# A gated Mamba-2 block with routed experts: expert words read ahead of the tile loop, one conv unit ahead of the cumulative sums, silus spread over tiles, another order in the last chunk

## The chip, the cores and the metric

The kernel runs on one core of a Trainium2 chip. TensorE (PE in the profile) multiplies matrices, VectorE (DVE) and GpSimd (POOL) do elementwise work, ScalarE (ACT) evaluates functions such as exp and silu, and SyncE (SP) issues most of the DMA transfers. Each engine runs its own instruction stream in order, and the streams meet only at semaphores, which this kernel sets and waits for by hand. The metric is the device time of one execution in microseconds (us).

## The reference, cut to what matters

The input x has 16 sequences of 512 tokens with 256 channels. Two branches work on a layernorm of x, and the output joins them:

```python
xn = _layernorm(x)
# branch 1, Mamba-2: in_proj, conv of 4 taps, chunked scan, gate, rms norm, out_proj
zxbcdt = norm(xn) @ in_proj_w.T
dt = softplus(zxbcdt[..., -8:] + dt_bias)
xBC = silu(conv(xBC) + conv_b)
a_cum = cumsum(a_c, -1)                     # per chunk of 128 tokens
Y_diag = einsum('bcln,bcsn,bhcls,bcshp->bclhp', Cc, Bc, Lmat, Xc)
Y_off = einsum('bcln,bchpn,bhcl->bclhp', Cc, prev, exp(a_cum))
y = rms(((Y_diag + Y_off) + D * xs) * silu(z)) * rms_w
s = xn + y @ out_proj_w.T
# branch 2: one of 8 experts for each token
idx = argmax(xn @ sign(tile_sigs).T)
g = silu(xn @ W[idx] + b[idx])
return x + s * g
```

## The kernel before, in words

The program has three stages, and every engine has a hand-written stream for each.

The **first pass and setup** normalizes all tokens, stores transposed copies of them, scores the experts and scatters the token rows into tiles sorted by expert. After it, TensorE computes the first sequence's projections: `x_in(0, 0, u, True)` makes conv unit u of six in one of two banks (units 0 to 3 are x, 4 and 5 are B and C), `z_in` one of four gate units. For each conv unit ScalarE writes the first tap (`tap_zero`) and VectorE adds three more (`conv`); a unit's bank comes free when its last tap is done (`conv_step`). Between them lies the softplus of dt on VectorE (L986 to L995, with a reciprocal at L987), then on TensorE the cumulative sums (`cs_mm`, L1271), which ScalarE copies (`cs_copied`) and TensorE transposes (L1276), and a split of the result on VectorE (L1003 to L1008). Also in there, VectorE makes two small tables from the counts of tokens per expert: `tb`, the block of each tile, and `te`, the expert numbers of eight tiles packed into one word.

The **tile stage** runs 72 tiles of 128 tokens through their experts' weights, in nine groups of FG = 8. SP loads a tile (`ffn_x`, L328) eight tiles ahead, when the transposes of the tile eight before have been done, and stores the gate rows of two tiles at a time (L352) after their silu. TensorE transposes tile n + 2 (L1291) and then multiplies tile n (L1308, L1311); ScalarE and VectorE split the transposed tile into a high and a low half (L680, L1016), and ScalarE takes the silu of the product (L690). For each group TensorE reads the group's word of `te` into a register (L1296) and takes the weights' address from its bits. The first and last group are written out, the seven between are a hardware loop.

The **main stage** runs the scan over 16 sequences of four chunks. In chunk c of sequence s (n = 4s + c) TensorE does the state's part of Y (L1397), the Y matmuls of the eight heads (L1404), `x_by_token` (transposes of the next chunk's x, L1322), `decay` (L1336), the new state (L1419), `CB` (L1349, L1350), and beside them the next sequence's conv and gate units (`x_in` L1246, `z_in` L1251) and the chunk before's `square_sums` (L1375) and `out_proj` (L1383). ScalarE copies the transposed x (L699), exponentiates the decays (L695), writes D·x into the bank of Y (L713), squares, taps, and in chunk 2 takes the silu of the next sequence's six conv units in two instructions, `silu_x` (L645) and `silu_BC` (L649). VectorE makes Xdt (L1040), the mask product (`Em`, L1030), Y (L1112, L1118), the state S (L1129, L1132), three taps of two conv units in each of chunks 0 to 2 (L976) and `over_rms` (`fo`, L1091), which reads the result of `out_proj`. The order of the work is the order in which these calls are written.

## Time and profile before

| | |
|---|---|
| time, median of 3 runs | 869.57 us (868.23 to 871.34) |
| the profiled execution | 870.51 us, of which the trace spans 868.5 us |
| busy share of the span | PE 85%, DVE 77%, ACT 68%, POOL 52% |
| chain that ended last | PE 50%, ACT 20%, DVE 15%, issue 6%, DMA 4% |

A busy share is an average over stages with different limits. The chain is followed back from the last instruction, at each step to what released it. "Issue" is time in which an engine waited for nothing that the profile shows.

### The profile page before, as it was taken

The page shows a single profiled execution, that of the slowest core. Times are in us where ns is not written, and L with a number is a line of the kernel's source. Part 1 is how long each engine was busy: PE and PEld are TensorE (multiplying, and loading weights), DVE is VectorE, ACT ScalarE, POOL GpSimd, SP SyncE. Part 2 cuts the span into 40 slices and gives each one's busy share as a digit, 9 for nine tenths or more (in the row PEclk, how much of TensorE's full clock was granted, in tenths as well). Part 3 has the DMA queues.
Part 4 walks back from the last instruction along what each step waited for, and adds up shares of the span by engine and source line. Part 5 has one row for each costly group of instructions (what it writes and reads, how often), then busy time and mean ns, then how long its engine had stood idle before and what let it go on. Part 6 is the DMA issues. An engine that isn't in the chain of part 4 may idle for free.

```text
span 868.5 us, 17069 instructions
## 1 busy us (share of the span) xinstructions
PE 737.5 (85%) x5002; PEld 509.5 (59%) x5003; DVE 670.2 (77%) x1291; ACT 592.9 (68%) x1126; POOL 448.1 (52%) x543
## 2 busy tenths in 40 slices
PE   4565455688989999999999999999999999999983
PEld 2564422466766666666666666666666666666663
DVE  4999876733349798888979888897988889798862
ACT  5686732555566968778686876868687686877741
POOL 6386777310024545555454555645465464546553
PEclk9555566799999999999999999999999999999998
DMA  6875462587662050414224051432505133150410
GB/s 183 309 267 215 166 247 103 159 262 229 215 179 68 27 129 21 137 44 117 70 78 130 18 136 47 113 73 75 132 16 136 53 107 84 65 137 13 113 37 24
DMA packets 76806, 102.79 MB, mean 118 GB/s; under 512 B 10553, under 2 KB 60033, under 8 KB 76769
## 3 DMA queue, kind: packets, MB, share of 16 engines
q1 hardware_dynamic: 68593, 82.72, 32.1%
q0 software_dynamic: 7072, 18.83, 7.0%
q10 hardware_dynamic: 1104, 0.79, 0.3%
q8 instruction: 19, 0.31, 0.1%
q14 instruction: 18, 0.15, 0.1%
HBM read 64.94 MB, written 37.36 MB: 118 GB/s over the span
## 4 chain that ended last, share of the span: by engine, by line
PE 50%; ACT 20%; DVE 15%; issue 6%; DMA 4%; POOL 2%; SPq 2%; ACTq 0%; DVEq 0%; POOLq 0%
PE bank L1383 9%; PE bank L1251 9%; PE bank L1246 7%; PE bank L1404 6%; ACT Em L695 4%; ACT xc L645 4%; PE bank L1397 3%; PE bank L1322 3%; ACT L695 2%; ACT L645 2%; DMA ffn_x<-sorted_scratch 2%; DVE xc L976 2%; ACT xsT L699 2%; PE bankL L1311 2%; PE bank L1311 2%
## 5 line engine op out<-in xcount | busy, mean ns | idle before, releaser
L976 DVE SCALAR_TENSOR_TENSOR xc<-bank,conv_w_scaled,xc 128x511 f32<-128x511 f32 (+2 forms) x288 | 213.9, 743 | 33.5 <-ACT xc L634 29.9
L544 POOL TENSOR_TENSOR y<-y,sz 128x512 f32<-128x512 f32 x48 | 61.2, 1275 | 174.0 <-DVE y L1112 173.9
L1246 PE MATMUL bank<-xT,w_in 128*128 128x512 f16 x576 | 143.3, 386 | 4.2 <-DVE xc L976 3.2
L1383 PE MATMUL bank<-w_out,y 128*128 128x256 f32 x512 | 122.5, 382 | 5.1 <-DVE BT L1035 4.5
L699 ACT ACTIVATE xsT<-bank 128x512 f32<-128x512 f32 x64 | 37.9, 593 | 110.2 <-PE bank L1322 110.1
L1383 PEld LDWEIGHTS bank<-w_out,y 128*128 128x128 f32 x512 | 97.2, 191 | 24.3 <-DVE BT L1035 5.3
L1246 PEld LDWEIGHTS bank<-xT,w_in 128*128 128x128 f16 x576 | 56.9, 99 | 68.8 <-issue 9.6
L634 ACT ACTIVATE xc<-bank,conv_bias_all,conv_w_scaled 128x512 f32<-128x512 f32 x96 | 74.2, 774 | 28.2 <-PE bank L1246 28.0
L1251 PE MATMUL bank<-xT,w_in 128*128 128x512 f16 x372 | 90.4, 379 | 2.6 <-DVE S L1132 1.8
L1030 DVE SCALAR_TENSOR_TENSOR Em<-Em,bank 128x1024 f32<-128x1024 f32 x64 | 77.6, 1212 | 9.3 <-ACT Em L695 9.3
L713 ACT ACTIVATE bank<-xc,D_by_channel 128x128 f32<-128x128 f32 x256 | 79.1, 365 | 0.0
L519 POOL DMA_INDIRECT gin<-gate_scratch,gidx x64 | 63.6, 993 | 27.3 <-issue 15.2
L452 POOL DMA_INDIRECT sorted_scratch<-xn_all,pos_all x64 | 65.7, 1027 | 18.6 <-issue 18.0
L500 POOL TENSOR_TENSOR Xw<-xsT,w_all 128x512 f32<-128x512 f32 x48 | 50.1, 1044 | 48.1 <-ACT xsT L699 48.1
L1016 DVE TENSOR_TENSOR ffn_xT<-bank,ffn_xT 128x256 f16<-128x256 f32 x72 | 30.4, 424 | 55.7 <-ACT ffn_xT L680 55.7
L1404 PE MATMUL bank<-Em,Xdt 128*64 128x128 f32 x1024 | 70.0, 279 | 2.2 <-DVE Xdt L1040 2.2
L1082 DVE TENSOR_REDUCE ysq_sums<-ysq 128x128 f32<-128x512 f32 x64 | 66.7, 1042 | 2.3 <-ACT ysq L748 2.3
L695 ACT ACTIVATE Em<-bankL 128x1024 f32<-128x1024 f32 x64 | 65.2, 1019 | 0.4 <-PE bankL L1336 0.3
L1224 PE MATMUL bank<-ident,x1g 128*128 128x128 f32 x128 | 29.2, 399 | 41.7 <-DVE x1g L920 40.4
L1404 PEld LDWEIGHTS bank<-Em,Xdt 128*64 128x64 f32 x1024 | 54.6, 136 | 13.4 <-issue 5.0
L1040 DVE TENSOR_TENSOR Xdt<-bank,dt_all 128x512 f32<-128x512 f32 x64 | 43.8, 684 | 20.7 <-ACT xsT L699 20.6
L1251 PEld LDWEIGHTS bank<-xT,w_in 128*128 128x128 f16 x372 | 35.5, 107 | 33.9 <-DVE S L1132 3.8
(232 smaller groups left out, 1608.5 us busy)
## 6 DMA issues: line engine op xcount, KB each, us to landing
ea_by_channel<-ea_scratch SPq DMA_DIRECT2D x30, 512.0 KB, 7.9
ffn_x<-sorted_scratch SPq DMA_DIRECT2D x72, 128.0 KB, 2.4
gate_scratch<-ffn_gate SPq DMA_DIRECT2D x36, 256.0 KB, 2.6
xT_scratch<-xTs SPq DMA_DIRECT2D x16, 512.0 KB, 3.3
xT<-xT_scratch SPq DMA_DIRECT2D x16, 512.0 KB, 9.9
out<-ob SPq DMA_DIRECT2D x16, 512.0 KB, 10.7
xg<-in_L_attn_x SPq DMA_DIRECT2D x15, 512.0 KB, 4.6
xin<-in_L_attn_x SPq DMA_DIRECT2D x15, 512.0 KB, 3.5
```

Of the source, the lines that this page charges most:

```text
L452: pool.indirect_dma_start(out=sorted_d, out_offset=bass.IndirectOffsetOnAxis(ap=pos_all[:, n:n + 1], axis=0), in_=xn_all[:, n, :], in_offs ...
L519: pool.indirect_dma_start(out=gin[:, b, c, :], out_offset=None, in_=gate_d, in_offset=bass.IndirectOffsetOnAxis(ap=gidx[:, b, c:c + 1], ax ...
L634: act.activation(xc[:, b, u, :], bank[u % 2][:, :], ACT.Identity, bias=cbx[:, u:u + 1], scale=cws[:, u, TAPS - 1:TAPS]).then_inc(tap0, 1)
L695: act.activation(Em[:, c % 2, :, :].rearrange("p h (f l) -> p f h l", f=2), bankL[:, :].rearrange("p (f h l) -> p f h l", f=2, h=H), ACT.E ...
L713: last = act.activation(bank[4][:, k * P:(k + 1) * P], xc[:, b, k, c * P:(c + 1) * P], ACT.Copy, scale=D_ch[:, k:k + 1])
L976: nc.vector.scalar_tensor_tensor(xc[:, b, u, tap:], bank[u % 2][:, 0:SEQ - tap], cws[:, u, TAPS - 1 - tap:TAPS - tap], xc[:, b, u, tap:], ...
L1030: nc.vector.scalar_tensor_tensor(Em[:, c % 2, :, :], Em[:, c % 2, :, :], 1.0, bank[3][:, 0:P].unsqueeze(1).to_broadcast([P, H, P]), ALU.mi ...
L1082: nc.vector.tensor_reduce(ysh[:, c % 2, :], ysq[:, :].rearrange("p (k t) -> p t k", t=P), AX.X, ALU.add).then_inc(half_ready, 1)
L1246: last = mm(bank[u % 2][:, :], wz[:, w, k, DI + u * P:DI + (u + 1) * P], xT[:, b, a, k, :], start=(i == 0), stop=(i == 3 * KT - 1))
L1251: last = mm(o, wz[:, w, k, m * P:(m + 1) * P], xT[:, b, a, k, :], start=(i == 0), stop=(i == 3 * KT - 1))
L1383: last = mm(bank[3][:, 2 * P:], y[:, c, k, :], wo[:, k, :], start=(k == 0), stop=(k == ZT - 1))
L1404: last = mm(bank[4][64 * (h % 2):64 * (h % 2) + 64, (h // 2) * P:(h // 2 + 1) * P], Xdt[:, c % 2, h * HD:(h + 1) * HD], Em[:, c % 2, h, :] ...
```

## The change

There are five edits. VectorE does the first two operations of the softplus's second half (add 2, reciprocal) before it waits for the small matmul (`rows_mm`) of the tile tables. Conv unit 2 is computed and tapped ahead of the cumulative sums, and unit 3 ahead of their transposes. The first sequence's silus are no longer two instructions ahead of the tiles, but six pieces of 512 columns behind the silus of tiles 2 to 7. TensorE reads all nine expert words ahead of the first tile, and the loop over the seven groups is written out. In the main stage `z_in` stands ahead of `square_sums`, and in the last chunk of a sequence `out_proj` stands right behind the Y matmuls.

```diff
@@ scalar
             act.sem_inc(sz_ready, 1)
+            tap_zero(0, 0, 2)
             act.wait_ge(cs_mm, 1)
...
-            for u in range(2, 5):
+            for u in range(3, 5):
                 tap_zero(0, 0, u)
...
-            silu_x(0, 0)
-            silu_BC(0, 0)
...
                     act.activation(gt[:, r, :], f_out(r), ACT.Silu, scale=1.0 / WS).then_inc(fsilu, 1)
+                    if first and 1 < r < FG:
+
+                        u = r - 2
+                        if u == 0:
+                            act.wait_ge(corrected, 2)
+                        last = act.activation(xc[:, 0, u, :], xc[:, 0, u, :], ACT.Silu)
+                        if u == ZT - 1:
+                            last.then_inc(xs_ready, 1)
+                        if u == XT - 1:
+                            last.then_inc(xc_ready, 1)
@@ vector
             nc.vector.tensor_reduce(tcol[0:FT, :], tmask[0:FT, :, :], AX.X, ALU.add).then_inc(cols_ready, 1)
+            dve.wait_ge(softexp_out, 1)
+            link(nc.vector.tensor_scalar(t[2][:, :], t[1][:, :], 2.0, None, ALU.add))
+            link(nc.vector.reciprocal(t[2][:, :], t[2][:, :]))
             dve.wait_ge(rows_mm, 1)
...
             conv(0, 0, 0, (1, 2, 3))
-            dve.wait_ge(softexp_out, 1)
-            link(nc.vector.tensor_scalar(t[2][:, :], t[1][:, :], 2.0, None, ALU.add))
-            link(nc.vector.reciprocal(t[2][:, :], t[2][:, :]))
@@ tensor
                 z_in(0, 0, k, z_bank0(k))
+            x_in(0, 0, 2, True)
             pe.wait_ge(tb_ready, 1)
...
             last.then_inc(cs_mm, 1)
-            x_in(0, 0, 2, True)
+            x_in(0, 0, 3, True)
             pe.wait_ge(cs_copied, 1)
...
-            for u in range(3, XT):
+            for u in range(4, XT):
...
+            expert_words = [nc.tensor.value_load(te[0:1, q:q + 1], min_val=0, max_val=E ** FG - 1) for q in range(FT // FG)]
+
             def experts(q, more, first):
 
-                word = nc.tensor.value_load(te[0:1, bass.ds(q, 1)], min_val=0, max_val=E ** FG - 1)
+                word = expert_words[q]
...
-            with pe.Fori(1, FT // FG - 1) as q:
+            for q in range(1, FT // FG - 1):
                 experts(q, True, False)
...
                     last.then_inc(yd_done, 1)
+                    if c == CPS - 1:
+                        pe.wait_ge(B_evac, n + 1)
+                        out_proj(n - 1, (c - 1) % CPS)
...
+                    if conv_now:
+                        if c < CPS - 1:
+                            pe.wait_ge(S_ready, 3 * s + c + 1)
+                        else:
+                            pe.wait_ge(yo_ready, 3 * s + c)
+                        z_in(s + 1, 1 - b, c, bank[5][:, :])
                     if not first_chunk(first, c):
...
                         square_sums(n - 1, (c - 1) % CPS)
-                    if conv_now:
-                        if c < CPS - 1:
-                            pe.wait_ge(S_ready, 3 * s + c + 1)
-                        else:
-                            pe.wait_ge(yo_ready, 3 * s + c)
-                        z_in(s + 1, 1 - b, c, bank[5][:, :])
...
-                    if not first_chunk(first, c):
-                        if c < CPS - 1 or more:
-                            pe.wait_ge(B_evac, n + 2)
+                    if c < CPS - 1 and not first_chunk(first, c):
+                        pe.wait_ge(B_evac, n + 2)
                         out_proj(n - 1, (c - 1) % CPS)
```

How the instructions stand is shown at two places. The first is TensorE's stream at the end of setup, from the cumulative sums on. `bank<-xT,w_in` at L1246 (L1253 after the change) is `x_in`, `bank<-t,tri` to `bank<-t,suf` are the sums, `bank<-ident,t` their transposes, `bank<-ident,ffn_x` a tile's. Before:

```order
L1271 MATMUL bank<-t,tri 128x512 [waits a_ready,z_evac,tb_ready]
L1271 MATMUL bank<-t,ones 128x512
L1271 MATMUL bank<-t,suf 128x512
L1246 MATMUL bank<-xT,w_in 128x512 [waits conv_step,xT_loaded0]
L1246 MATMUL bank<-xT,w_in 128x512 x5
L1276 MATMUL bank<-ident,t 128x128 [waits cs_copied]
...
L1291 MATMUL bank<-ident,ffn_x 128x128 [waits z_evac,conv_step,exps_done,fw_split,ft_loaded0,fb_loaded,te_ready]
```

The same place of the changed kernel, on the same engine:

```order
L1253 MATMUL bank<-xT,w_in 128x512 [waits conv_step,xT_loaded0]
L1253 MATMUL bank<-xT,w_in 128x512 x5
L1279 MATMUL bank<-t,tri 128x512 [waits a_ready,z_evac,tb_ready]
L1279 MATMUL bank<-t,ones 128x512
L1279 MATMUL bank<-t,suf 128x512
L1253 MATMUL bank<-xT,w_in 128x512 [waits conv_step,xT_loaded0]
L1253 MATMUL bank<-xT,w_in 128x512 x5
L1284 MATMUL bank<-ident,t 128x128 [waits cs_copied]
...
L1302 TENSOR_LOAD tile_expert [waits conv_step,z_evac,fw_split,exps_done,fb_loaded,te_ready]
L1302 ISA x2
L1302 TENSOR_LOAD tile_expert
```

One unit moved ahead of the sums and another took its place behind them; the waits for the last conv and the rest now stand on the first of nine reads, and the first tile's transposes come behind the ninth.

The second place is TensorE's stream in the last chunk of a sequence inside the main loop. L1404 (L1414) are the Y matmuls, L1322 (L1332) `x_by_token`, L1349 and L1350 (L1359, L1360) `CB`, L1375 (L1385) `square_sums`, L1251 (L1258) `z_in`, L1246 (L1253) `x_in`, L1383 (L1393) `out_proj`. Before:

```order
L1404 MATMUL bank<-Em,Xdt 64x128 x7
...
L1322 MATMUL bank<-ident,xc 128x128 [waits xsT_evac,xs_ready]
L1322 MATMUL bank<-ident,xc 128x128 x3
L1349 MATMUL bank<-xc 128x128 [waits fo_ready,B_evac,xc_ready]
L1350 MATMUL bank<-ident,xc 128x128
L1375 MATMUL bankL<-one_col,ysq_sums 128x1 [waits ms_ready,half_ready,exp_done]
L1251 MATMUL bank<-xT,w_in 128x512 [waits yo_ready]
L1251 MATMUL bank<-xT,w_in 128x512 x5
...
L1246 MATMUL bank<-xT,w_in 128x512 [waits conv_step]
L1246 MATMUL bank<-xT,w_in 128x512 x5
L1383 MATMUL bank<-w_out,y 128x256 [waits fo_ready,gated,B_evac]
```

The changed kernel at the same place:

```order
L1414 MATMUL bank<-Em,Xdt 64x128 x7
L1393 MATMUL bank<-w_out,y 128x256 [waits fo_ready,gated,B_evac]
L1393 MATMUL bank<-w_out,y 128x256 x3
...
L1332 MATMUL bank<-ident,xc 128x128 [waits xsT_evac,xs_ready]
L1332 MATMUL bank<-ident,xc 128x128 x3
L1359 MATMUL bank<-xc 128x128 [waits fo_ready,B_evac,xc_ready]
L1360 MATMUL bank<-ident,xc 128x128
L1258 MATMUL bank<-xT,w_in 128x512 [waits yo_ready]
L1258 MATMUL bank<-xT,w_in 128x512 x5
L1385 MATMUL bankL<-one_col,ysq_sums 128x1 [waits ms_ready,half_ready,exp_done]
```

`out_proj` moved from the end of the chunk to the place between the Y matmuls and `x_by_token`, and its wait for `fo_ready` with it; `z_in` and `square_sums` changed places.

## Rows read from the trace of the kernel before

**Rows 1.** Waits of TensorE, whole execution: us in total, times, longest.
```profile
PE bank L1322 <- ACT xc L645: 12.8, 15, 0.9
```

**Rows 2.** Timeline of TensorE, a last chunk: start, us, what, [idle before <- releaser].
```profile
400.55 1.09 PE L1404 MATMUL bank<-Em,Xdt 128*64 128x128 f32 x16
402.49 0.66 PE L1322 MATMUL bank<-ident,xc 128*128 128x128 f32 x4 [0.85 <-ACT xc L645]
403.43 0.49 PE L1349 MATMUL bank<-xc 128*128 128x128 f32 x2 [0.29 <-ACT xc L649]
...
406.60 1.89 PE L1383 MATMUL bank<-w_out,y 128*128 128x256 f32 x8
408.42 1.09 PE L1404 MATMUL bank<-Em,Xdt 128*64 128x128 f32 x16
```

**Rows 3.** Timeline of ScalarE from that chunk on.
```profile
403.29 0.58 ACT L699 ACTIVATE xsT<-bank 128x512 f32<-128x512 f32 x1
...
406.80 0.78 ACT L634 ACTIVATE xc<-bank,conv_bias_all,conv_w_scaled 128x512 f32<-128x512 f32 x1 [0.53 <-PE bank L1246]
...
410.13 0.60 ACT L699 ACTIVATE xsT<-bank 128x512 f32<-128x512 f32 x1 [0.70 <-PE bank L1322]
...
414.65 0.77 ACT L634 ACTIVATE xc<-bank,conv_bias_all,conv_w_scaled 128x512 f32<-128x512 f32 x1
...
420.38 0.60 ACT L699 ACTIVATE xsT<-bank 128x512 f32<-128x512 f32 x1 [2.96 <-PE bank L1322]
```

**Rows 4.** Timeline of VectorE from that chunk to the next sequence's last.
```profile
404.62 1.21 DVE L1030 SCALAR_TENSOR_TENSOR Em<-Em,bank 128x1024 f32<-128x1024 f32 x1
...
415.45 2.31 DVE L976 SCALAR_TENSOR_TENSOR xc<-bank,conv_w_scaled,xc 128x511 f32<-128x511 f32 x3 [0.93 <-ACT xc L634]
...
422.78 0.68 DVE L1132 TENSOR_TENSOR S<-bank,Sd 128x512 f32<-128x512 f32 x1
...
438.75 0.48 DVE L1091 SCALAR_TENSOR_TENSOR fo<-bank,rstd,xn 128x256 f32<-128x256 f32 x1
```

**Rows 5.** Waits of TensorE in the tile stage, 172 to 252 us.
```profile
PE bank L1291 <- issue: 7.0, 8, 1.1
PE bank L1291 <- DMA ffn_x<-sorted_scratch: 2.3, 3, 1.0
```

**Rows 6.** Timeline of TensorE, first tiles and the second group's start.
```profile
159.17 1.75 PE L1291 MATMUL bank<-ident,ffn_x 128*128 128x128 f32 x6 [5.84 <-issue]
162.88 0.39 PE L1308 MATMUL bank<-ffn_b,pick 128*128 x1 [1.96 <-DVE ffn_xT L1016]
...
173.15 0.43 PE L1291 MATMUL bank<-ident,ffn_x 128*128 128x128 f32 x2 [0.82 <-issue]
```

**Rows 7.** Line L1296: count, duration ns min/median/max, first and last start.
```profile
L1296 PEldq TENSOR_LOAD <-tile_expert x9: 297/454/690, 159.3 to 242.8; - x9
```

**Rows 8.** Timeline of VectorE in setup.
```profile
120.97 0.22 DVE L956 COPY tmp_te<-bank 1x72 f32<-1x72 f32 x1 [2.00 <-PE bank L1261]
...
125.49 3.35 DVE L987 RECIPROCAL t<-t 128x512 f32<-128x512 f32 x1
...
146.43 4.54 DVE L976 SCALAR_TENSOR_TENSOR xc<-bank,conv_w_scaled,xc 128x511 f32<-128x511 f32 x6 [6.90 <-ACT xc L634]
...
154.31 4.53 DVE L976 SCALAR_TENSOR_TENSOR xc<-bank,conv_w_scaled,xc 128x511 f32<-128x511 f32 x6
```

**Rows 9.** Chain that ended last, around the first tile: start, us, what.
```profile
159.06 1.90 ACT xc L645
160.96 0.94 ACT xc L649
```

**Rows 10.** Tile stage: us, busy of PE, PEld, DVE, ACT, POOL, clock, DMA share, GB/s.
```profile
173.10:251.60 78.50, 69.67 (x574) 53.30 (x575) 26.33 (x62) 42.41 (x125) 3.66 (x6) 1.00 0.73 225
```

**Rows 11.** SyncE's queue in the tile stage.
```profile
182.39 0.90 SPq L328 DMA_DIRECT2D ffn_x<-sorted_scratch  x2
...
184.58 0.90 SPq L328 DMA_DIRECT2D ffn_x<-sorted_scratch  x2
```

## The prediction

> **What bounds the kernel now.** The profiled execution took 870.51 us, of which 868.5 are the span of the trace; the median of the three timed runs is 869.57, 0.9 below the profiled one. The change touches three stages, and each has its own last wait, so I read them one by one.
>
> In the main stage (from 251.6 us on, 16 sequences of four chunks) the reader should look at the waits of TensorE: the largest is x_by_token waiting for ScalarE's silu of the next sequence, 12.8 us in 15 waits, one for each boundary between two sequences [rows 1]. The timeline of TensorE through one last chunk shows it in place [rows 2]: the Y matmuls (L1404) start at 400.55; then come 0.85 us idle, x_by_token (L1322) at 402.49, 0.29 us idle for the second silu, the C·B product (L1349) at 403.43, and last of all, at 406.60, the output projection of the chunk before (L1383). Everything else there is back to back. A sequence takes 37.88 us (the next one's x_by_token waits again, at 440.37).
>
> ScalarE [rows 3] and VectorE [rows 4] are dense in long stretches of that sequence, so TensorE cannot be sped up at will: they are the next limit.
>
> In the tile stage (the experts, about 159 to 251 us) TensorE stands still for two things: 7.0 us in 8 gaps at the starts of groups of eight tiles that no semaphore explains ("issue"), and 2.3 us in 3 waits for a tile's load [rows 5]. The 0.82 us gap at 173.15 [rows 6] is one of the eight; the read of the group's expert word (TENSOR_LOAD at L1296, nine in all), and a check of it, lie in it [rows 7].
>
> Before the first tile the chain is VectorE's: two waits of it matter, 2.00 us at 120.97 and 6.90 us at 146.43 [rows 8], and then ScalarE's two silus [rows 9].
>
> **Setup: two of VectorE's waits are filled.** The first moved piece, the add and the reciprocal (the latter 3.35 us [rows 8]), now stands in front of the wait that showed 2.00 us idle. What follows that wait comes 1.9 us later, but those operations and the first conv are short, and behind them the reciprocal is gone, so the rest of the softplus and all behind it is earlier by what was idle: -1.9 us. The second piece, x unit 2 ahead of the cumulative sums, with its tap ahead of them on ScalarE, lets conv unit 2 run inside the 6.90 us wait instead of after it. Six taps took 4.54 us [rows 8], three are 2.3: -2.3 us. x unit 3 now stands between the sums and the transposes, which wait for ScalarE's copy of the sums in any case. The last conv ended at 154.31 + 4.53 = 158.84 [rows 8]; it should end near 154.6.
>
> **Setup: nine reads at once.** They stand behind the wait for that last conv, so nothing hides them; before, the first read lay under the silus. One read took 0.297 to 0.690 us, median 0.454 [rows 7]. Lower bound: 9 x 0.297 = 2.7 us. Upper bound: nine full gaps of 0.82 = 7.4 us. These will find the engine empty, which speaks for the short end, but each is followed by its check: I take 0.55 a read, 5.0 us. The tile transposes, at 159.17 before [rows 6], then start at 154.6 + 5.0 + 0.1 = 159.7, half a microsecond later than before.
>
> The trace's reads are shorter than a rule has them: the Trainium skill, page "DMA: Bandwidth & Descriptors", section "Latency and other measured facts", gives a tensor_load a floor of about 600 ns, and the shortest here took 297 ns. By that floor nine reads would be an estimated 5.4 us before any check, and the sum at least 0.4 us worse.
>
> **Setup: silus out of the way.** Before, the two silus ran from 159.06 to 161.90 [rows 9] and the first tile matmul came at 162.88 [rows 6], 0.98 after their end. Without them the first matmul follows its own transposes (1.75 us for three tiles [rows 6], so 0.6) by 0.98: 159.7 + 1.6 = 161.3 instead of 162.88, -1.6 us for setup and first tile together. The six silu pieces then lie in tiles 2 to 7. By their old time each is 2.84 / 6 = 0.47 us. ScalarE was busy 42.41 us over the 62 tiles of the window from 173.1 to 251.6 [rows 10], 0.68 a tile; with a piece it has 1.15, where a tile takes 78.5 / 62 = 1.27 on the average. I count that as hidden; if TensorE could do a tile in 1.0, the cost would be 6 x 0.15 = 0.9 us. Nothing but the main stage's first x_by_token needs the result.
>
> **Tile stage.** The eight gaps hold 7.0 us. Where a load is late, an earlier TensorE only waits longer: three groups waited for a load [rows 5], and there I give the gap back, 3 x 0.87 = 2.6. Left: -4.4 us. Lower bound of the gain: nothing, if every load is as late as those three. Upper bound: all 7.0 and the 2.3. SP would allow that: its turn for two tiles is 184.58 - 182.39 = 2.19 us [rows 11], 31 turns are 67.9 against a window of 78.5 us [rows 10]. The loop also becomes straight code, seven groups written out. TensorE's first group is straight code already, and between 162.88 and 173.15 the timeline has no issue gap, so I price code loading at nothing.
>
> **Main stage.** The output projection moves ahead of x_by_token in each last chunk. From L1383 to the next L1404 is 408.42 - 406.60 = 1.82 us [rows 2]. The Y matmuls end 0.85 before x_by_token started, at 401.64; with 1.82 in between, x_by_token starts at 403.46, 0.97 later, finds both silus done (ScalarE is free of them at 403.29 [rows 3]) and does not wait. TensorE then does the rest of the chunk without the 0.29 and without the projection, and reaches the next Y matmuls 0.85 + 0.29 = 1.14 us earlier. TensorE alone would so give 17.1 us over 15 boundaries.
>
> But ScalarE's copy of the transposed x, at 403.29, is now about 0.86 late (x_by_token takes 0.66 [rows 2], so 403.46 + 0.66 = 404.1). Behind it ScalarE is dense but for 0.53 before the tap at 406.80 and 0.70 before the copy at 410.13 [rows 3]. These two waits are for TensorE, which is early, so they close: 1.23 - 0.86 = 0.37 earlier at the tap of 414.65. From that tap VectorE runs dense, from the conv at 415.45 (0.93 of waiting for the tap) to the state S at 422.78 [rows 4], for which z_in waits. z_in now stands ahead of the square sums, so these come behind that wait instead of inside it, at 0.1 to 0.2 us (my estimate: their waits are gone, their own matmul is one column). So about 0.2 us of gain is carried into chunk 2 and to VectorE's over_rms (fo) in the last chunk: 438.75 + 0.48 - 0.2 = 439.03 [rows 4]. That is a new wait: the moved projection needs fo, and TensorE is ready for it a few tenths before. So x_by_token of the next boundary starts at 439.03 + 0.06 + 1.82 = 440.91, and from 403.46 that is 37.45 us a sequence instead of 37.88: -0.43, fifteen times -6.5 us. Bounds: 0 (ScalarE and VectorE keep their old pace) and -17.1.
>
> **The sum.** -1.6 - 4.4 - 6.5 = -12.5 us on 870.5: 858.0 for an execution like the profiled one, 857.1 against the median.
>
> **Rivals.** (1) The wait for fo does not bind, and ScalarE's chain is looser than its rows look: the main stage gives 17.1, the whole 23.1: 846.5. For it: ScalarE has 2.96 us of idle time before the copy at 420.38 [rows 3]; against it: VectorE waited for ScalarE's tap, not for TensorE, at 415.45 [rows 4]. (2) The wait only moves: ScalarE's path sets the sequence, the main stage gives nothing: 863.6. For it: that path has only 1.23 us of slack before the tap; against it: this exceeds the 0.86. (3) The tile stage stays bound by loads, as in three of eight groups: setup and main stage alone, -8.1, 861.5. (4) Both of these: -1.6, so 868.0, and no change that can be measured (about 0.3% of this kernel, 2.6 us, is what runs can tell). (5) Slower: x_by_token is 0.97 later at each boundary and nothing is regained, because the copy, Xdt and the mask behind it come too late for the next Y matmuls. From x_by_token to those TensorE would have only 408.42 - 402.49 - 0.29 - 1.82 = 3.82 us of work [rows 2]; the path through ScalarE and VectorE took 404.62 + 1.21 - 402.49 = 3.34 to the end of the mask [rows 4]. Once it takes 0.5 us more it decides; at its worst it costs 0.97 x 15 = 14.6, less the 6.0 of the other stages: 878.2.
>
> **Numbers.** The forecast (within 5 us) has 0.50; rival (1) 0.15, (2) 0.15, (3) 0.08, (4) 0.06, (5) 0.06. Predicted: 857.1. The range 847 to 865 takes in the forecast, (2), (3) and half of (1), 0.8. Faster by over 0.3%: 0.87; within: 0.06; slower: 0.07.
>
> **What the profile after would show.** Right: no wait of x_by_token for the silu; a short wait of the projection for fo in last chunks; a sequence of 37.4 to 37.5 us; ScalarE's waits of 0.53 and 0.70 gone; no issue gaps at the groups' starts, but longer waits for ffn_x in three groups; nine TENSOR_LOADs in a row from about 154.7 on, taking 5 us; a first tile matmul near 161.3. Wrong: Y matmuls that wait for Em or Xdt at each boundary (5), a sequence of 37.9 (2) or 36.7 (1), a tile stage as long as before (3). The prediction fails most easily in the two terms that are small differences of long dense chains: the 0.43 a sequence, and which loads are late.

## The result, and the profile after

The changed kernel takes 864.56 us (median of 20 runs, 858.14 to 869.14) where the kernel before takes 869.73 (20 runs, 868.22 to 872.08): a ratio of 0.9936, 95% interval 0.9925 to 0.9948. That is 5.2 us, where 12.5 were forecast. The profiled execution took 865.63 us, its span is 863.5 instead of 868.5, and these 5.0 us divide as follows (first tile matmul and first x_by_token read from TensorE's timeline):

| stretch of the span, us | before | after | difference | forecast |
|---|---|---|---|---|
| up to the first tile matmul | 162.88 | 163.25 | +0.4 | -1.6 |
| from there to the first x_by_token | 88.58 | 87.66 | -0.9 | -4.4 |
| from there to the end | 617.06 | 612.61 | -4.4 | -6.5 |

TensorE's waits over the whole execution (total, times, longest) show what went and what came. The silu wait of [rows 1] is gone. So is the tile stage's idle time without a releaser ([rows 5], 7.0 us in 8 gaps); the 12.4 us shown here lie ahead of the first tile. But the wait for a tile's load is 10.3 us where it was 2.3, and there are two new waits in the main stage: the z unit (L1258) for the state S, 1.5 us in each first chunk, and the moved projection (L1393) for fo.

```profile
PE bank L1258 <- DVE S L1136: 21.0, 14, 1.5
PE bank L1299 <- issue: 12.4, 1, 12.4
PE bank L1299 <- DMA ffn_x<-sorted_scratch: 10.3, 5, 4.0
PE bank L1393 <- DVE fo L1098: 2.5, 10, 0.6
```

**Setup.** VectorE's timeline answers to [rows 8]: the reciprocal now runs where the 2.00 us wait was and ends 1.8 us behind the old end of that wait (122.78 against 120.97), close to the 1.9 forecast; the last conv tap ends at 153.90 + 0.75 = 154.65.

```profile
119.43 3.35 DVE L964 RECIPROCAL t<-t 128x512 f32<-128x512 f32 x1
122.82 0.22 DVE L966 COPY tmp_te<-bank 1x72 f32<-1x72 f32 x1
...
153.90 0.75 DVE L986 SCALAR_TENSOR_TENSOR xc<-bank,conv_w_scaled,xc 128x509 f32<-128x509 f32 x1
```

The line of the nine reads, with all that its instructions are (count, duration in ns, first and last start), answers to [rows 7]; TensorE's timeline behind it to [rows 6].

```profile
L1302 PEldq TENSOR_LOAD <-tile_expert x9: 297/310/560, 155.0 to 160.8; - x9
L1302 PEldq FUSED_REGOPS  x9: 146/146/165, 155.8 to 161.2; - x9
L1302 PEldq SEQ_ASSERT  x9: 18/18/28, 156.0 to 161.4; - x9
```

```profile
161.44 1.54 PE L1299 MATMUL bank<-ident,ffn_x 128*128 128x128 f32 x6 [12.44 <-issue]
163.25 0.39 PE L1318 MATMUL bank<-ffn_b,pick 128*128 x1 [0.27 <-DVE ffn_xT L1023]
```

The reads run from 155.01 to 161.38, one after the other with nothing beside them on TensorE.

**Tile stage.** TensorE's timeline has its two longest waits here:

```profile
191.92 0.69 PE L1299 MATMUL bank<-ident,ffn_x 128*128 128x128 f32 x2 [4.00 <-DMA ffn_x<-sorted_scratch]
...
211.74 0.44 PE L1299 MATMUL bank<-ident,ffn_x 128*128 128x128 f32 x2 [4.02 <-DMA ffn_x<-sorted_scratch]
```

GpSimd's timeline has the two loads of ea_by_channel (512 KB each, for the first sequence), issued 9 and 7 us ahead of the ends of these waits:

```profile
182.75 0.66 POOL L483 DMA_DIRECT2D ea_by_channel<-ea_scratch  x1 [7.30 <-ACT ffn_gate L687]
204.32 0.62 POOL L483 DMA_DIRECT2D ea_by_channel<-ea_scratch  x1 [20.91 <-ACT ffn_gate L687]
```

The view of the transfers, for 184 to 185 us (queue, count, KB each, median us from issue to landing), shows that the two tile loads issued right behind the first of them took 7.6 us to land; over the kernel before's stage the median is 2.3:

```profile
ffn_x<-sorted_scratch SPq DMA_DIRECT2D x2, 128.0 KB, 7.6
```

The kernel before has the same two transfers, and there the pair of tile loads beside the first took 6.5 us; but its TensorE never waited over 1.0 us for a load [rows 5]. New is not the late load, but that TensorE arrives earlier.

The starts of the products show what the loop had cost. The step from the last tile of a group to the first of the next was 2.17 us before, and is 0.98 now. Before (L1308), then after (L1318):

```profile
171.39 0.27 PE L1308 MATMUL bankL<-ffn_b,pick 128*128 x1
173.56 0.28 PE L1308 MATMUL bank<-ffn_b,pick 128*128 x1
...
202.68 0.27 PE L1318 MATMUL bankL<-ffn_b,pick 128*128 x1
203.66 0.27 PE L1318 MATMUL bank<-ffn_b,pick 128*128 x1
```

The eight such steps of the kernel before took 1.89 to 2.46 us, 9.9 us more than eight of 0.98; the 7.0 us of listed gaps are a part of that. Most other tiles of its loop took 1.01 to 1.06 us, where a tile now takes 0.98.

**Main stage.** TensorE's timeline from one last chunk to the next answers to [rows 2]. The projection follows the Y matmuls, x_by_token doesn't wait, and its period is 439.80 - 402.17 = 37.63 us, where it was 37.88. TensorE stands still at 411.85, for S, and is then dense to the 0.22 us before the next projection.

```profile
399.13 1.09 PE L1414 MATMUL bank<-Em,Xdt 128*64 128x128 f32 x16
400.36 1.96 PE L1393 MATMUL bank<-w_out,y 128*128 128x256 f32 x8
402.17 0.60 PE L1332 MATMUL bank<-ident,xc 128*128 128x128 f32 x4
...
411.85 1.47 PE L1258 MATMUL bank<-xT,w_in 128*128 128x512 f16 x6 [1.50 <-DVE S L1136]
...
438.00 1.96 PE L1393 MATMUL bank<-w_out,y 128*128 128x256 f32 x8 [0.22 <-DVE fo L1098]
439.80 0.60 PE L1332 MATMUL bank<-ident,xc 128*128 128x128 f32 x4
```

ScalarE [rows 3] has lost its waits of 0.53 and 0.70 and is dense from 402.80 to the tap at 412.91; the silu of three z units, 407.03 to 408.50, is in that run. VectorE [rows 4] now waits 1.01 us at 408.59 with no releaser named; the product there, y times sz, needs that silu, and starts 0.09 behind its end.

```profile
402.80 0.60 ACT L706 ACTIVATE xsT<-bank 128x512 f32<-128x512 f32 x1 [0.80 <-PE bank L1332]
...
407.03 1.47 ACT L654 ACTIVATE sz<-sz 128x1536 f32<-128x1536 f32 x1
...
412.91 0.76 ACT L634 ACTIVATE xc<-bank,conv_bias_all,conv_w_scaled 128x512 f32<-128x512 f32 x1
```

```profile
408.59 0.69 DVE L1125 TENSOR_TENSOR y<-bank,sz 128x512 f32<-128x512 f32 x1 [1.01 <-issue]
...
411.11 0.68 DVE L1136 COPY S<-bank 128x512 f32<-128x512 f32 x1
...
413.70 2.31 DVE L986 SCALAR_TENSOR_TENSOR xc<-bank,conv_w_scaled,xc 128x511 f32<-128x511 f32 x3 [0.58 <-ACT xc L634]
...
416.89 0.47 DVE L1098 SCALAR_TENSOR_TENSOR fo<-bank,rstd,xn 128x256 f32<-128x256 f32 x1
417.47 0.69 DVE L1113 TENSOR_TENSOR yo<-bank,ea_by_channel 128x512 f32<-128x512 f32 x1
...
421.24 0.68 DVE L1139 TENSOR_TENSOR S<-bank,Sd 128x512 f32<-128x512 f32 x1
...
437.38 0.47 DVE L1098 SCALAR_TENSOR_TENSOR fo<-bank,rstd,xn 128x256 f32<-128x256 f32 x1
```

### The profile page after: what moved, and what is told of

It reads as the page before. It is cut to its first block, busy times and chain, and to the rows that moved or that the text cites. A ratio compares the mean times of both kernels' runs of the same rounds, so it can differ in the third digit from the quotient of the medians.

```text
span 863.5 us, 16981 instructions
## 1 busy us (share of the span) xinstructions
PE 730.5 (85%) x5002; PEld 518.1 (60%) x5002; DVE 671.9 (78%) x1291; ACT 593.3 (69%) x1130; POOL 448.8 (52%) x543
## 4 chain that ended last, share of the span: by engine, by line
PE 46%; DVE 17%; ACT 12%; issue 11%; POOL 7%; DMA 4%; SPq 2%; DVEq 0%; ACTq 0%; POOLq 0%
PE bank L1393 10%; PE bank L1258 7%; PE bank L1253 7%; DVE xc L986 7%; POOL sorted_scratch L452 5%; PE bank L1414 4%; PE bank L1407 3%; PE bank L1332 3%; ACT Em L702 3%; DMA ffn_x<-sorted_scratch 2%; PE bank L1321 2%; ACT sz L654 2%; PE bankL L1321 2%; ACT xsT L706 2%; ACT bank L720 2%
## 5 line engine op out<-in xcount | busy, mean ns | idle before, releaser
L1253 PE MATMUL bank<-xT,w_in 128*128 128x512 f16 x576 | 142.5, 384 | 5.6 <-DVE xc L986 3.1
L1393 PE MATMUL bank<-w_out,y 128*128 128x256 f32 x512 | 124.8, 387 | 7.3 <-DVE BT L1042 3.9
L1393 PEld LDWEIGHTS bank<-w_out,y 128*128 128x128 f32 x512 | 95.0, 191 | 25.2 <-issue 6.8
L1258 PE MATMUL bank<-xT,w_in 128*128 128x512 f16 x372 | 90.7, 380 | 22.9 <-DVE S L1136 21.0
L1253 PEld LDWEIGHTS bank<-xT,w_in 128*128 128x128 f16 x576 | 57.0, 105 | 59.3 <-issue 8.0
L1258 PEld LDWEIGHTS bank<-xT,w_in 128*128 128x128 f16 x372 | 34.0, 98 | 70.8 <-DVE S L1136 27.8
L1414 PE MATMUL bank<-Em,Xdt 128*64 128x128 f32 x1024 | 70.8, 281 | 3.1 <-DVE Xdt L1047 2.2
L1231 PE MATMUL bank<-ident,x1g 128*128 128x128 f32 x128 | 31.6, 427 | 38.8 <-DVE x1g L927 38.4
L1414 PEld LDWEIGHTS bank<-Em,Xdt 128*64 128x64 f32 x1024 | 55.2, 137 | 15.4 <-issue 6.9
```

Source lines behind the costliest of these rows:

```text
L1253: last = mm(bank[u % 2][:, :], wz[:, w, k, DI + u * P:DI + (u + 1) * P], xT[:, b, a, k, :], start=(i == 0), stop=(i == 3 * KT - 1))
L1258: last = mm(o, wz[:, w, k, m * P:(m + 1) * P], xT[:, b, a, k, :], start=(i == 0), stop=(i == 3 * KT - 1))
L1393: last = mm(bank[3][:, 2 * P:], y[:, c, k, :], wo[:, k, :], start=(k == 0), stop=(k == ZT - 1))
L1414: last = mm(bank[4][64 * (h % 2):64 * (h % 2) + 64, (h // 2) * P:(h // 2 + 1) * P], Xdt[:, c % 2, h * HD:(h + 1) * HD], Em[:, c % 2, h, :] ...
```

## The experiments

Sixteen kernels, each beside runs of the kernel before on the same chip. All compute the whole. The table has the median and the ratio to the kernel before with its 95% interval, and from the profiled execution the first tile matmul, the first x_by_token, the period to the second x_by_token of a first chunk ("first"), and the usual period of the later sequences. The median is that of several executions; the other columns are of one.

A part of the column "first" is TensorE's clock. Behind a 2.16 us wait for the first sequence's Xdt the granted clock fell in some executions: over the 4.4 us from there its mean was 0.64 in the kernel before and 0.61 in the changed one, but 1.00 in e3 and e7, which are the two with 36.79 us.

| run | median us | ratio | first tile | main starts | first | period |
|---|---|---|---|---|---|---|
| before | 869.73 | 1 | 162.88 | 251.46 | 37.37 | 37.88 |
| changed | 864.56 | 0.9936 (0.9925-0.9948) | 163.25 | 250.91 | 38.36 | 37.63 |
| e1 | 865.50 | 0.9946 (0.9930-0.9962) | 163.58 | 252.81 | 38.30 | 37.62 |
| e2 | 861.69 | 0.9902 (0.9873-0.9931) | 159.88 | 250.22 | 38.27 | 37.63 |
| e3 | 866.74 | 0.9964 (0.9947-0.9980) | 162.58 | 251.72 | 36.79 | 37.62 |
| e4 | 864.72 | 0.9938 (0.9925-0.9951) | 163.39 | 251.85 | 39.17 | 37.42 |
| e5 | 860.61 | 0.9881 (0.9865-0.9898) | 159.27 | 242.72 | 42.20 | 37.62 |
| e6 | 864.43 | 0.9941 (0.9926-0.9957) | 158.50 | 238.02 | 48.82 | 37.62 |
| e7 | 860.67 | 0.9891 (0.9873-0.9909) | 159.11 | 247.61 | 36.79 | 37.62 |
| e8 | 852.68 | 0.9786 (0.9764-0.9808) | 163.22 | 255.05 | 37.56 | 36.65 |
| e9 | 863.92 | 0.9928 (0.9914-0.9942) | 159.65 | 244.00 | 45.98 | 37.62 |
| e10 | 857.59 | 0.9861 (0.9841-0.9881) | 159.72 | 235.86 | 47.57 | 37.63 |
| e11 | 855.09 | 0.9832 (0.9814-0.9849) | 163.28 | 251.15 | 38.38 | 36.95 |
| e12 | 841.55 | 0.9661 (0.9634-0.9687) | 159.29 | 235.36 | 47.45 | 36.65 |
| e13 | 836.75 | 0.9609 (0.9584-0.9635) | 159.51 | 236.99 | 40.18 | 36.65 |
| e14 | 837.94 | 0.9624 (0.9601-0.9646) | 158.65 | 233.88 | 42.96 | 36.65 |
| e15 | 835.66 | 0.9602 (0.9580-0.9623) | 160.28 | 237.84 | 38.87 | 36.65 |
| e16 | 836.35 | 0.9618 (0.9599-0.9637) | 159.18 | 236.61 | 37.57 | 36.65 |

### e1_main_alone: which part of the change pays

The kernel before, with the main-stage part of the diff alone; here its piece in the last chunk (`z_in` also stands ahead of `square_sums`).

```diff
+                    if c == CPS - 1:
+                        pe.wait_ge(B_evac, n + 1)
+                        out_proj(n - 1, (c - 1) % CPS)
```

> The kernel before with the new order of the last chunk alone (projection ahead of x_by_token, z unit ahead of the square sums); setup and tile stage as before. Theory A (the main stage gains by this order alone, and VectorE's state in the first chunk limits it): a sequence takes 37.63 us as in the changed kernel's trace, the main stage is 4.4 us shorter, the median is about 865.3 us, and the z unit of the first chunk waits about 1.5 us for the state S. Rival B (the main stage's gain came partly from the new setup, through the order in which data arrive): the gain is 2 us or less, 867.7 or more.

865.50 us, the period is 37.62, and the z unit waits 21.0 us in 14 waits for S, as in the changed kernel. Theory A. All the rest of the change together is worth the 0.9 us to 864.56, which the two intervals don't separate from nothing.

### e2_reads_early and e7_reads_in_loop: what the nine reads cost

e2 moves the reads ahead of the waits for the last conv, z units and exponentials:

```diff
             pe.wait_ge(te_ready, 1)
+            expert_words = [nc.tensor.value_load(te[0:1, q:q + 1], ...) for q in range(FT // FG)]
...
             pe.wait_ge(exps_done, 3)
-            expert_words = [nc.tensor.value_load(te[0:1, q:q + 1], ...) for q in range(FT // FG)]
```

> The changed kernel with the nine reads of expert words placed right behind the last x unit of the setup, ahead of the waits for the last conv. Theory A (the reads lie bare on the way to the first tile, since they stand behind that wait): they run from about 149 to 155.4 us, and the tile transposes start when the first tile's load lands, at 156.8 instead of 161.4: -4.7 us at the first tile. If later tiles keep their pace the median is about 860 us. Rival B (the tile stage is bound by its loads, so TensorE only waits longer): the first tile comes 4.7 us earlier, the waits for ffn_x grow by about as much, from 10.3 to about 15 us, and the median stays within 1 us of 864.6.

The first tile comes 3.4 us earlier, now held by its load alone. The main stage starts only 0.7 earlier: once the first tiles are in, TensorE waits 10.6 us for loads. The median is 2.9 us lower than the changed kernel's, between the theories; the two ratios' intervals just overlap, and the runs scatter from 858.5 to 867.0.

e7 undoes the reading ahead and keeps the rest, the straight code too:

```diff
-                word = expert_words[q]
+                word = nc.tensor.value_load(te[0:1, q:q + 1], min_val=0, max_val=E ** FG - 1)
```

> The changed kernel with one read of an expert word at the start of each group of eight tiles, as before, all else as changed (straight code, silus spread, new setup, new last chunk). Theory A (the stage is bound by tile loads, so a read costs nothing where TensorE would wait for a load anyway): the first tile comes 4.5 us earlier than the changed kernel's, the gaps of about 0.8 us are back at eight groups, the waits for ffn_x fall from 10.3 us to 6 or less, and the main stage starts at 249 to 251.5 us: median 862 to 865, no slower than the changed kernel. Rival B (TensorE's own work sets the stage, so each read counts): 8 gaps of 0.87 us less the 4.7 gained at the first tile make it 2 to 3 us slower, 867.

860.67 us: 3.9 us faster than the changed kernel. The first tile comes 4.1 us earlier, and the gaps at the groups' starts don't come back at their old size. TensorE's waits from 159 to 248 us:

```profile
PE bank L1299 <- DMA ffn_x<-sorted_scratch: 7.4, 6, 3.3
PE bank L1299 <- issue: 1.5, 4, 0.5
```

Four gaps of 0.17 to 0.54 us with the read in straight code, against eight of 0.87 on average in the loop [rows 5]. So most of a gap came with the loop (its turn, or the read's computed address) and not with the read as such. e10 below, whose TensorE waits for no load behind its first tiles, has the price of a read in straight code: the eight steps into a group take 1.24 to 1.63 us, 3.2 us in all above 0.98, or 0.40 a read. The reads ahead put 6.4 us bare on the way to the first tile and save about half of that behind it, which the wait for loads would have swallowed in part. Of the 5.1 us that e7's profiled execution is shorter, 3.3 lie ahead of the main stage, and 1.6 are its first sequence with the full clock.

### e3, e5, e6: what holds the tile stage

e3 moves the two loads of ea_by_channel behind silu 62, on the same queue:

```diff
...
+            pool.wait_ge(fsilu, 62)
             for i in range(2):
-                pool.wait_ge(fsilu, 2 * FG * (i + 1))
                 pool.dma_start(eab[64 * i:64 * (i + 1), 0, :, :], ...)
...
```

> The changed kernel with the two 512 KB loads of ea_by_channel for the first sequence, issued from GpSimd's queue, moved from silu 16 and silu 32 to silu 62 of 72, behind nearly all tile loads. Theory A (these two transfers delay the tile loads next to them): the two 4.0 us waits for ffn_x near 192 and 212 us vanish, with the half clock behind them; the main stage starts 8 to 10 us earlier, and the median is about 855.5 us. Rival B (SyncE's turn of load, word and store for two tiles sets the pace, and the waits fall where TensorE has caught up with it): the sum of the waits for ffn_x stays near 10 us, at other tiles, and the median stays within 1.5 us of 864.6.

Both 4 us waits are gone. The view of e3's transfers has the pair of tile loads issued at 184.55 and 185.12, whose like took 7.6 us in the changed kernel, and the pair issued beside the moved loads, at 235.43 and 236.00:

```profile
ffn_x<-sorted_scratch SPq DMA_DIRECT2D x2, 128.0 KB, 3.7
...
ffn_x<-sorted_scratch SPq DMA_DIRECT2D x2, 128.0 KB, 8.3
```

TensorE's timeline shows the wait that follows:

```profile
242.74 0.69 PE L1300 MATMUL bank<-ident,ffn_x 128*128 128x128 f32 x2 [4.50 <-DMA ffn_x<-sorted_scratch]
```

The place of the delay goes with the transfers, so they cause it. I had put them too early: four tile loads were still to come. The median, 866.74, is no better.

e5 puts all three 512 KB loads of the first sequence behind silu 68, with e2's early reads; e6 moves the gate stores to GpSimd's queue as well:

```diff
-                    sp.wait_ge(fsilu, n + 1)
-                    sp.dma_start(gate_d[2 * i * P:2 * (i + 1) * P, :]...
+            for i in range(34):
+                pool.wait_ge(fsilu, 2 * i + 2)
+                pool.dma_start(gate_d[2 * i * P:2 * (i + 1) * P, :]...
```

> The changed kernel with the reads early (as in the run before that had them behind the last x unit) and all three 512 KB loads of the first sequence (xin and both halves of ea_by_channel) on GpSimd's queue behind silu 68 of 72, where every tile load but the last two has been issued. Theory A (only those transfers make tile loads late): no tile load takes over 4.5 us before tile 70, the waits for ffn_x inside the stage sum to under 3 us, tiles run at 0.98 us, the main stage starts at 232 to 235 us, and the median is 844 to 848 us. Theory B (SyncE's turn of 2.19 us for two tiles, one word, two loads and a store, is the next bound): the loads land in time after their issue, but from about tile 16 on they are issued 2.19 us apart, TensorE uses up its head start and waits 7 us or more in many waits, and the main stage starts at 238 to 243 us: median 850 to 855.

> The kernel of e5_all_late with the 36 gate stores issued from GpSimd's queue, idle in this stage, instead of SyncE's; SyncE has only words and tile loads. Theory B (SyncE's turn is the bound): SyncE's turn for two tiles falls from 2.19 to about 1.6 us, the waits for ffn_x fall below 2 us, TensorE runs tiles at 0.98 us, the main stage starts at 231 to 235 us, 5 us or more before e5_all_late's, and the median is that much lower. Theory A (the transfers themselves, stores and loads together, set the pace): the main stage starts within 1.5 us of e5_all_late's.

e5: no load takes over 4.1 us, and the main stage starts at 242.72, 8.2 earlier than the changed kernel's and 7.5 earlier than that of e2, which has the same early reads, as theory B has it; TensorE still waits 5.4 us in 6 waits, for loads that SyncE issues late. Its queue there, with the turn of 202.87 - 200.69 = 2.18 us for two tiles, is that of [rows 11]:

```profile
200.69 0.90 SPq L328 DMA_DIRECT2D ffn_x<-sorted_scratch  x2
201.64 0.43 SPq L352 DMA_DIRECT2D gate_scratch<-ffn_gate  x1
202.87 0.90 SPq L328 DMA_DIRECT2D ffn_x<-sorted_scratch  x2
```

e6 takes the store out of that turn, and the main stage starts another 4.7 us earlier. It is not the 231 to 235 expected: GpSimd first waited for the constants and its loads of the cumulative sums, so the first stores were late, ScalarE waited for them, and TensorE stood 4.6 us behind it. But both gave most of it back at once: their first sequences are 4 and 10 us longer than the changed kernel's.

### e4, e8, e11: what limits a sequence of the main stage

e4 makes the state S early in the first chunk:

```diff
+                    if c == 0:
+                        x_times_dt(n + 1, 1)
+                        dve.wait_ge(snew_done, 3 * s + 1)
+                        nc.vector.tensor_copy(S[:, :], bank[5][:, :]).then_inc(S_ready, 1)
                     if conv_now:
                         conv(s + 1, 1 - b, 2 * c, (2,))
```

> The changed kernel with VectorE's Xdt product and the copy of the state S in each first chunk moved ahead of two conv taps, so that S is ready about 1.2 us earlier. Theory A (the late state S holds up TensorE's z unit by 1.5 us in each first chunk, and from there TensorE is dense to the last chunk): the wait falls to about 0.3 us, a sequence takes 36.6 to 37.0 us instead of 37.63, and the median is 10 to 15 us lower, near 852. Rival B (ScalarE's dense run from its copy of the transposed x to its tap, 402.80 to 413.57, sets the sequence): the wait goes, but a sequence stays at 37.5 to 37.7 us and the median within 2 us of 864.6, with longer waits of the projection for fo.

Rival B. The wait for S falls to 0.18, and another of 0.95 stands one chunk later, for the S that comes behind ScalarE's tap and VectorE's dense run from it:

```profile
411.65 1.47 PE L1259 MATMUL bank<-xT,w_in 128*128 128x512 f16 x6 [0.18 <-DVE S L1129]
...
422.90 1.47 PE L1259 MATMUL bank<-xT,w_in 128*128 128x512 f16 x6 [0.95 <-DVE S L1140]
```

A sequence gains 0.21 us only, 3 us in 14; the median, 864.72, doesn't show even that; in the profiled execution the main stage started 0.9 later and its first sequence took 0.8 more. So the largest wait in the main stage's list, 21.0 us, was nearly free.

e8 takes the z silu out of ScalarE's dense run on top of e4, e11 without e4:

```diff
                     if c == CPS - 2 and conv_now:
                         silu_x(s + 1, 1 - b)
                         silu_BC(s + 1, 1 - b)
-                    if c == CPS - 1 and conv_now:
                         silu_z(s + 1, 1 - b)
...
                         dve.wait_ge(sz_ready, s + 1)
+                        dve.wait_ge(z_evac, 4 * (s + 1))
```

> The kernel of e4_s_early with ScalarE's silu of three z units right behind the silu of B and C, where ScalarE stood idle 0.78 us waiting for x_by_token, instead of behind xn in the dense run of the last chunk. Theory A (ScalarE's dense run from its copy of the transposed x to its tap sets a sequence): the copy comes 0.6 us later, but the tap 0.7 to 0.8 us earlier, VectorE's state of the second chunk too, the waits for S fall from 0.95 to under 0.4 us, and a sequence takes 36.6 to 36.9 us instead of 37.42: median 853 to 857. Rival B (the longer path through copy, Xdt and mask to the next Y matmuls, or VectorE's own dense run, takes it back): a sequence stays at 37.3 to 37.6 us, median within 2.5 us of 864.7.

> The changed kernel with ScalarE's silu of three z units right behind that of B and C; VectorE's order as in the change. Theory A (ScalarE's dense run alone sets the sequence once this silu is out of it; VectorE's late state S of the first chunk is the smaller wait, which was late because of the same silu): a sequence takes 36.6 to 37.0 us, close to the 36.65 of e8_silu_z_behind, and the median is 853 to 857. Rival B (S stays late for want of the two taps' place): the z unit still waits 1 us or more for S in each first chunk and a sequence takes 37.2 us or more, median 859 or more.

Theory A in both: 36.65 and 36.95 us a sequence. The 0.3 between them is the early S again: in e11 the z unit still waits 0.7 us for it in each first chunk. ScalarE's timeline in e8 shows the silu where the 0.80 of waiting was. The copy starts at 403.52, and the tap ends its dense run 8.88 us behind it (after the change: 412.91 - 402.80 = 10.11):

```profile
402.15 1.47 ACT L654 ACTIVATE sz<-sz 128x1536 f32<-128x1536 f32 x1
403.52 0.58 ACT L706 ACTIVATE xsT<-bank 128x512 f32<-128x512 f32 x1
...
412.40 0.76 ACT L634 ACTIVATE xc<-bank,conv_bias_all,conv_w_scaled 128x512 f32<-128x512 f32 x1
```

The same move ends VectorE's wait of 1.01 us for that silu, in e8 as in e11; no run here separates it from ScalarE's shorter run.

### e9, e10, e12: both limits of the tile stage removed

e9 is e7 with SyncE issuing the three 512 KB loads behind the last tile load; e10 adds e6's stores, with GpSimd's small loads behind store 5; e12 adds the main stage of e8.

```diff
+                if n + FG == FT - 1:
+                    for i in range(2):
+                        sp.dma_start(eab[64 * i:64 * (i + 1), 0, :, :], ...).then_inc(ea_loaded[0], 16)
+                    sp.dma_start(xin[:, 0, :, :], x_g[0]).then_inc(xin_loaded[0], 16)
```

> The kernel of e7_reads_in_loop with xin and both halves of ea_by_channel for the first sequence issued by SyncE right behind the last tile load, so that neither a tile load nor GpSimd's products stand behind them. Theory A (these transfers make the tile loads late, and in e5_all_late it was GpSimd's wait for them that gave the gain back in the first sequence): the main stage starts at 241 to 244.5 us, the first sequence's x_by_token period is back at 36.8 to 38.5 us instead of 42.2, and the median is 853 to 857. Rival B (the data themselves are late for the first sequence, whoever issues them): the first period is 41 us or more and the median stays at 859 to 862.

> The kernel of e9_seq0_sp with the 36 gate stores on GpSimd's queue and the three small loads of the cumulative sums behind store 5 there, so that GpSimd doesn't wait in front of its stores. Theory A (SyncE's turn of 2.19 us for two tiles is the bound left in the tile stage): its turn falls to about 1.2 to 1.6 us, TensorE waits for ffn_x under 2 us after the first tile, the main stage starts at 231 to 236 us, 7 us or more before e9_seq0_sp's, and the median is 846 to 850. Rival B (GpSimd's stores land late and the first sequence's gather or products pay for it): the main stage starts early, but the first sequence is 4 us or more longer and the median is within 2 us of e9_seq0_sp's.

> The kernel of e10_stores_pool2 with the main stage of e8_silu_z_behind (36.65 us a sequence). If the two gains add: a tile stage that ends at 231 to 236 us and fifteen sequences 0.98 us shorter than the change's 37.63 each, so 14 to 15 us less than e10_stores_pool2: a median of 832 to 836. If the first sequence gives back what the tile stage gains: 844 or more.

The tile stage went as expected: 244.00, then 235.86 us. In e10 TensorE is busy 73.80 of 75.00 us (the columns are those of [rows 10]):

```profile
160.00:235.00 75.00, 73.80 (x635) 63.28 (x633) 33.95 (x79) 50.90 (x147) 27.03 (x38) 0.98 0.79 237
```

SyncE's shortest turn is 1.71 us there (two loads and a word), not the 1.2 to 1.6 I had expected. It is the turn and not a faster load that helps: in the stage a tile load lands in 3.1 us in e10 and in 2.2 in e9 (medians). But none of the three medians came out: the first sequence of e9 is 7.6 us longer than the changed kernel's, though GpSimd no longer waits for these loads. My reason for e5's loss, GpSimd's wait, falls with that. Rival B's number holds (41 or more), but the late data that it names are not what the trace shows first: ScalarE waits, for a gate store whose buffer its last silus need (e9):

```profile
252.54 0.66 ACT L686 ACTIVATE ffn_gate<-bankL 128x256 f32<-128x256 f32 x2 [9.71 <-DMA gate_scratch<-ffn_gate]
```

e12 is 16.0 us below e10, so the two gains add, but 5.5 us of the same wait are in it.

### e13 to e16: where the first sequence lost it

e13 spreads the three loads over the stage, e14 leaves them at the end and moves GpSimd's first gather behind a product, e15 does both, e16 holds SyncE's next 2 MB of loads until the gate stores have landed.

```diff
+                if n == 15:
+                    sp.dma_start(xin[:, 0, :, :], x_g[0]).then_inc(xin_loaded[0], 16)
+                if n in (27, 41):
...
                         sp.wait_ge(main_const, 2)
+                        for r in range(4):
+                            sp.wait_ge(g_stored[r], 16 * (FT // FG))
```

> The kernel of e12_best with the three 512 KB loads of the first sequence spread over the tile stage, on SyncE's queue behind the loads issued after tiles 15, 27 and 41, instead of behind the last tile load. Theory A (what the first sequence lost was the last gate stores, late beside these three transfers; in mid-stage they cost little, since SyncE's short turn lets loads run eight tiles ahead): the main stage starts at 235 to 238.5 us, ScalarE's 5.5 us wait for a gate store near 239 us falls below 1 us, GpSimd's 9 us wait for the gather below 3 us, the first x_by_token period is 37 to 40 us instead of 47.45, and the median is 831 to 836. Rival B (these transfers delay tile loads in mid-stage whatever SyncE's turn): TensorE waits 5 us or more for ffn_x in the stage, the main stage starts at 240 us or later, and the median is 838 or more.

> The kernel of e12_best with GpSimd's first gather, and its wait for all gate stores, moved behind the product Xw of the second chunk. Theory A (the late stores hold up ScalarE's last silus too, so this wait is only a part): TensorE's 4.2 us wait for Xw goes, the first period falls from 47.45 to about 43.5 us, ScalarE's wait of 5.5 us stays, and the median is 837 to 839. Rival B (GpSimd's order is the whole reason): the first period falls to 39 us or less and the median to 834 or less.

> e13_best_spread and e14_best_gather together. If the late stores were the reason, the gather's place no longer matters once they are in time: within 1 us of e13_best_spread. If both count, 2 us or more below it.

> The kernel of e15_best_both with SyncE's loads for the second and third sequence (xin, the cumulative sums, ea_by_channel, xT: 2 MB) held until all gate stores have landed. Theory A (these transfers make the last gate stores late, as those of the first sequence did in e12_best): the last two stores land in under 5 us instead of 9.5, ScalarE waits under 1 us in all for a store at the end of the tile stage, the first x_by_token period falls from 38.87 to 36.8 to 38 us, and the median is 832.5 to 835. Rival B (the stores are late for another reason, or the held loads are missed later): the first two periods sum to 75 us or more, and the median is 835.5 or more.

e13: the first period falls from 47.45 to 40.18, and TensorE waits 1.3 us for loads in mid-stage, though three 512 KB transfers are there again: with the short turn, loads run far enough ahead. GpSimd still waits 7.4 us for the last stores, not under 3, and the median, 836.75, is just above the range expected. e14: 42.96, theory A. e15: 38.87, and 1.1 us less than e13 in the median, between the two expectations. The view of e13's transfers has its last two stores, which took 9.5 us to land:

```profile
gate_scratch<-ffn_gate POOLq DMA_DIRECT2D x2, 256.0 KB, 9.5
```

Beside them lie the next sequences' loads, which SyncE, without stores of its own, issues from 227.7 to 231.9 us. The same view of e16, its last five stores:

```profile
gate_scratch<-ffn_gate POOLq DMA_DIRECT2D x5, 256.0 KB, 2.6
```

With SyncE's loads held, the stores land in 2.6 us and the first period is 37.57, as theory A has it. The median isn't: 836.35 against e15's 835.66, with ranges that overlap. The last 1 us of mechanism is in the trace and not in the time. e13, e15 and e16 are the fastest kernels here, 33 to 35 us below the kernel before and 28 or 29 below the changed one.

## Why the prediction was wrong

The time lies in the range, but 5.2 of the forecast 12.5 us came, and the three terms missed for three reasons: the price of the nine reads, the give-back of the tile stage, and a gain of the main stage that did not reach fo.

**Setup, -1.6 forecast, +0.4 measured.** The two filled waits of VectorE were right: the last conv ends at 154.65, forecast 154.6. The term that failed is the nine reads, sized 5.0 us and measured 6.4 (155.01 to 161.38). The read itself was not too short: eight of the nine took 0.297 to 0.373. But with its check each takes a turn of 0.64 to 0.73 us, the first 1.08, 0.71 on average, where I took 0.55; the upper bound of 7.4 held it. The reads began 0.3 later than forecast, and the first matmul came 1.8 instead of 1.6 behind the transposes. The Trainium skill, page "DMA: Bandwidth & Descriptors", section "Latency and other measured facts", has about 600 ns as the floor of a tensor_load. The trace differs on the load, 310 ns in the median. The estimate of 5.4 us made from that floor was nearer to the 6.4 than mine, but it counted no check. The worse omission is that I priced reads on the path against gaps off it: e7, the changed kernel without this move, is 3.9 us faster.

**Tile stage, -4.4 forecast, -0.9 measured.** The gaps went, as forecast. They were even worth more than the 7.0 put down, 9.9 by the steps of the products. What failed is the give-back, 0.87 us in three groups: load waits grew by 8.0 us (2.3 to 10.3), not by 2.6, and behind the two long waits TensorE ran at the lower clock, which made the tiles there about 3.9 us longer in all; the forecast had no such term. Two things hold the loads back. The 512 KB transfers of the first sequence make the loads beside them land in 7.6 us, where the like pair of e3, without the transfer, took 3.7; in e3 the delay moved with them. And SyncE's turn of 2.19 us for two tiles leaves TensorE, at 0.98 us a tile, no reserve to sit out a late load, shown by e10, where TensorE stopped waiting once stores were out of that turn. I had compared 31 turns with the stage as it was, 78.5 us for 62 tiles, and found room; for a TensorE that does a tile in 0.98 us, 62 tiles are 60.8 us, less than the 67.9 of the turns. Rival (3), which gave the tile stage nothing, was nearer than the forecast: 861.5, with 864.56 measured. Rival (2), 863.6, is nearest in number, but for a reason that didn't occur: the main stage did gain. The silus spread over tiles, put at nothing, were nearly that: one step among those tiles took 1.45 us instead of 0.98, with 0.30 of waiting for VectorE's split.

The Trainium skill, page "DMA: Bandwidth & Descriptors", section "Queues, rings and completion order", says that each DMA engine goes round the queues that have work, one packet at a time. The landing times above agree with such a sharing between SyncE's and GpSimd's queues; no run here shows the packets' order.

**Main stage, -6.5 forecast, -4.4 measured.** The forecast waits came and went as described: no wait for the silu, ScalarE's two waits closed, a short wait of the projection for fo (0.22). The step that failed is the 0.2 us carried from the tap to fo. The tap and VectorE's conv behind it did come 0.33 us earlier, counted from the Y matmuls (413.70 - 399.13 = 14.57, before 415.45 - 400.55 = 14.90), about the 0.37 forecast. But the 0.2 that I carried on to fo is not there: from the Y matmuls to fo it is 437.38 - 399.13 = 38.25 us, before 38.20. So the sequence is 37.63 instead of 37.45. Half of the 0.38 lost on the way stands at VectorE's next yo: it starts 0.58 us behind fo there (417.47 - 416.89), before 0.39 (419.02 - 418.63), since it needs TensorE's state part of Y (L1407), which comes behind the z unit's 1.50 us wait for S. The forecast had no wait for the first chunk's S; S is late in part because VectorE waits 1.01 us for the silu of z before it: without that wait, in e11, the wait for S is 0.7. e4, with S early and that 1.01 still there, has the 0.39 again and a sequence 0.21 shorter; e11 shows that the silu's place costs 0.7. Of the -4.4, 14 sequences make -3.6; the first one, slowed by its clock, +1.0, and the last one and the end -1.8. Rival (1), 17.1 us from this stage, was beyond what the order of TensorE's work gave; e8, whose main stage is 19.2 us shorter than before (597.85 against 617.06), moves ScalarE's and VectorE's work too. Rival (5), a loss at the copy, Xdt and mask, did not occur.

## What to carry to other kernels

Price an operation where it is put: a read costs 0.7 us on the bare path to the first tile, 0.4 inside the tiles in straight code, and less where the engine would wait for a load anyway. Before closing gaps on an engine, work out how fast it would run without them and compare every queue that feeds it with that pace, not with the pace of today. And take the longest wait in a list as a place to look, not as a price: 21 us of waiting for S were worth 3 us (0.21 in each of 14 sequences), while a 1.5 us silu in another engine's dense run, with hardly a wait to its name, was worth 0.7 in each.

## What the runs showed of the hardware

A word read on TensorE's sequencer takes 0.31 us and stops it for 0.71 with its check (changed kernel); between tiles it adds 0.40 (e10). A 128 KB load takes 2.0 us with no 512 KB transfer beside it and up to 9.4 beside two (e3), a 256 KB store 2.6 with SyncE's loads held (e16) and 9.2 to 10.0 beside 2 MB of them (e13, e15). Behind the two waits of 4.0 us in the changed kernel's tile stage the granted clock fell to the lower of its two levels, 1.2 GHz, for about 3.4 us each, where [rows 10] had the full clock through the whole stage, with no wait above 1.1 (columns as there):

```profile
191.90:195.30 3.40, 3.38 (x16) 2.55 (x17) 0.75 (x2) 1.15 (x3) 0.00 (x0) 0.50 0.67 222
212.40:215.80 3.40, 3.40 (x19) 2.60 (x17) 0.85 (x2) 1.21 (x4) 0.00 (x0) 0.50 0.83 279
```

The runs of the changed kernel scatter over 11 us, those of the kernel before over 4. That late loads, and the clock behind them, differ from run to run is a guess which no run here tested.
